# A fused attention and expert-row kernel: another table of places for the interleaved second layer, and the output projection ahead of the z transposes

## The chip, the cores and the metric

One core of a Trainium2 chip runs the whole program. The metric is the device time of one execution in microseconds (us), lower is better; times shown are medians of several runs of the same kernel. The engines are named as in the profile: PE is TensorE (PEld its weight loads), DVE is VectorE, ACT is ScalarE, POOL is GpSimd and SP is SyncE, which here only issues transfers.

## The reference

For x of shape (8, 1024, 256), that is eight sequences ("batches"), two sublayers follow one another. All is float32.

```python
h = layernorm(x) * (1 + ca) + sa
x = x + ga * attn(h)          # 16 heads of 32, both q and k through a softmax over the head's 32 entries,
                              # keys mixed with the key before (smear), causal, half of the heads with a decay,
                              # linear attention: (tril(q k^T * mask) / row sum) v, times silu(p), @ W_out, layernorm
h = layernorm(x) * (1 + cb) + sb
x = x + gb * ffn(h)           # router weight per row; the 127 rows with the largest weights are gathered,
                              # go through rmsnorm, 16-head rope attention among themselves, and a gelu MLP (256-1024-256),
                              # are scaled by their weight and scattered back; the other rows pass through
```

## The kernel before

**Tiles and slots.** Each batch has 1024 rows, worked on as NT = 8 tiles of 128 rows. One tile is one *slot* (`slot_work`, written once for each engine); `batch` runs eight slots. Batch 0 is written out, batches 1 to 6 are a loop, batch 7 is written out. Slot i of batch b does the attention of tile t = 8b + i, begins the layernorms of tile t + 3, and finishes tile t - 1 (its "tail": output projection, layernorm, residual, second layernorm, router weight).

**Order within a slot on PE** (before the change): transposes of q and the smeared keys of this tile; `project_k` of the next tile; `project_vp` of this tile, which waits for `o_n_ready` of the tile before (the banks that it writes were read by DVE's normalisation, L1581); `hook(4i)`; first half of the scores (`scores(0)`, L785); `settle(4i)`; `tail_1` (L770, transposes of the gated output of tile t - 1); the transposes of the keys; `project_q` of the next tile; `z_transpose` (L736); `scores(2)`, the second half of the scores, which waits for `probs_a`, since DVE has to read the first half (L1529) out of the same banks; `hook(4i+1)`; `tail_2` (L777, the output projection of tile t - 1: 8 matmuls of 128x256, called y below); `settle(4i+1)`; the state matmuls (L864, L873); the value matmuls of rows r = 0 and 1 (L881); `hook(4i+2)`; the wait for `probs_b` and the value matmuls of r = 2 and 3; `hook(4i+3)`.

**The other engines.** ACT copies the second scores out of PSUM (L1166), and POOL multiplies them with the causal mask (L587); that is `probs_b`. POOL's queue then goes on with `power` for var3 of the tail (L551), so that a late mask multiply makes the tail's reciprocal root late. DVE's order in a slot: copy of the keys (L1509), softmax of k, `hook(4i)`, gate, first scores (L1529), softmax of q, `ln_2a` (L1383), `hook(4i+1)`, then the tail beginning with the statistics of y (L1451), interleaved with the layernorms of tile t + 3, `tail_d` (L1473, waits for var3's root), and at the end the normalisation `o_n` (L1581); `hook(4i+2)`. `hook(4i+3)` is called on DVE, ACT and POOL near the start of the following slot, but on PE at the end of this one.

**The second sublayer** of batch b - 1 is cut into parts (`ffn(b, part)`) and threaded through the slots of batch b. `PART_AT` says at which place, 0 to 31, each part is called; place 4i + j is `hook(4i+j)` of slot i. The last batch's second sublayer runs after the loop, in the table's order, with nothing beside it. The parts: `wf` to `place` rank the 1024 router weights and find the threshold and each chosen row's slot (`rank0`, `rank1`, `least` are DVE passes over 1024 columns, L1597; `thr` transposes the minimum on PE, L896; `place` gives the one-hot matrix); `index` turns it into row numbers (L907), with which POOL issues three indirect gathers (`gathers`, L642 to L646); `gathered`, `norm`, `hn` normalise the rows; `hnT`, `qkv` (L931), `rope`; `mask`, `mask_sel` (L920) fetch the mask's rows; `scores0/1`, `probs0/1`, `values` (L984) are the attention; `foT`, `wo`, `hn2`, `hn2T`, `w1`, `inner`, `gelu`, `gT`, `w2` the rest, and the scatter comes with `w2`.

**Banks.** All of these parts use PSUM banks 6 and 7, which the slot itself uses for `tail_1`, the key transposes and the state matmuls. Therefore PE calls `settle(b - 1, h)` before it goes back to them: it looks from place h downwards for the nearest part with an entry in `readers` and waits until that part's reader (on ACT or DVE) is done.

Of the kernel before, what the change touches and what calls it, by code (L numbers as in the profile page):

```python
# [67 lines left out]
def after(eng, sem, count):  # L68

    if isinstance(count, int) and count <= 0:  # L70
        return
    eng.wait_ge(sem, count)


def adaln_kernel(nc, x, in_ln_w, in_ln_b, q_ln_w, q_ln_b, k_ln_w, k_ln_b, out_ln_w, out_ln_b,
# [29 lines left out]
    with ctx:  # L105
        def sb(name, shape, dt=F32):
            return ctx.enter_context(nc.sbuf_tensor(name, shape, dt))
# [120 lines left out]
        wf = sb("wf", [P, NT])  # L228
# [4 lines left out]
        thr = sb("thr", [P, 2])  # L233
# [22 lines left out]
        hn = sb("hn", [P, D])  # L256
# [6 lines left out]
        hnT = sb("hnT", [P, DC, P])  # L263
# [8 lines left out]
        foT = sb("foT", [P, DC, P])  # L272
        y1 = sb("y1", [P, D])
        hn2 = sb("hn2", [P, D])
        hn2T = sb("hn2T", [P, DC, P])
# [430 lines left out]
        def _(pe):  # L706
# [32 lines left out]
            def project(i, bank, n):  # L739

                nn = slice(E * n, E * (n + 1))
                for c in range(DC):
                    pe.matmul(ps[:, bank, :], zT[:, i % 2, 0, c, :], Whl[:, 0, c, nn], start=(c == 0), stop=False)  # L743
                    pe.matmul(ps[:, bank, :], zT[:, i % 2, 0, c, :], Whl[:, 1, c, nn], start=False, stop=False)  # L744
                    pe.matmul(ps[:, bank, :], zT[:, i % 2, 1, c, :], Whl[:, 0, c, nn], start=False, stop=False)  # L745
                return pe.matmul(ps[:, bank, :], ones_bf[:], bias3[:, nn], start=False, stop=True)
# [7 lines left out]
            def project_q(t, i):  # L754
                pe.wait_ge(zT_ready, t + 1)
                after(pe, q_shifted, t)
                project(i, 0, 0).then_inc(q_proj, 1)
# [15 lines left out]
            def tail_2(t, keys):  # L773
                pe.wait_ge(ogT_ready, t + 1)
                pe.wait_ge(k_shifted, keys)
                for c in range(EC):
                    mm = pe.matmul(ps[:, 1, 0:D], ogT[:, c, :], Wo_s[:, c, :], start=(c == 0), stop=(c == EC - 1))  # L777
                mm.then_inc(y_psum, 1)
# [14 lines left out]
            def smeared_keys(i):  # L793

                for g in range(G):
                    for r in range(4):
                        q = slice(QUAD * r, QUAD * (r + 1))
                        mm = pe.matmul(ps[q, 3, g * P:(g + 1) * P], key_columns(i % 2, slice(0, P), r, g),  # L798
                                       smear_mix[:, 4 * r + g, :], start=(g == 0), stop=True, skip_group_check=True)
                if i > 0:  # L800
                    end = slice(P - QUAD, P)
                    for g in range(G):
                        for r in range(4):
                            q = slice(QUAD * r, QUAD * (r + 1))
                            mm = pe.matmul(ps[q, 3, g * P:g * P + 1], key_columns((i - 1) % 2, end, r, g),  # L805
                                           smear_e[end, 4 * r + g:4 * r + g + 1], start=False, stop=True,
                                           skip_group_check=True)
                return mm

            def slot_work(b, i, first, last, hook):  # L810
                t = b * NT + i
                more = not (last and i == NT - 1)
                tail = not (first and i == 0)

                pe.wait_ge(k_scaled, t + 1)
                pe.wait_ge(q_exp, t + 1)
                after(pe, copied_b, t)
                for g in range(G):
                    mm = pe.transpose(ps[:, 2, g * P:(g + 1) * P], q_e[:, g * P:(g + 1) * P], ident[:])  # L819
                mm.then_inc(qT_psum, 1)  # L820
                smeared_keys(i).then_inc(kT_psum, 1)
                if more:
                    project_k(t + 1, i + 1)
                project_vp(t, i)
                hook(4 * i)
                pe.wait_ge(ks_ready, t + 1)
                pe.wait_ge(qT_ready, t + 1)
                scores(0).then_inc(scores_a, 1)

                if i > 0:  # L830
                    if not first:
                        settle(b - 1, 4 * i)
                elif not first:
                    pe.wait_ge(s["w2_used"], b)
                if tail:
                    tail_1(t - 1)

                for g in range(G):
                    mm = pe.transpose(ps[:, 6, g * P:(g + 1) * P], ksT[:, g, :], ident[:])
                mm.then_inc(kb_psum, 1)  # L840
                if more:
                    project_q(t + 1, i + 1)
                if not (last and i >= NT - 2):
                    pe.wait_ge(v_ready, t + 1)
                    z_transpose(t + 2)
                pe.wait_ge(probs_a, t + 1)
                scores(2).then_inc(scores_b, 1)
                pe.wait_ge(k_nat_ready, t + 1)
                if tail:
                    pe.wait_ge(ogT_ready, t)  # L850
                hook(4 * i + 1)
                if tail:
                    tail_2(t - 1, t + 2 if more else t + 1)
                if not first:
                    settle(b - 1, 4 * i + 1)

                pe.wait_ge(k_nat_ready, t + 1)
                pe.wait_ge(v_ready, t + 1)
                pe.wait_ge(vd_ready, t + 1)
                for g in range(G):  # L860
                    for r in range(4):
                        q = slice(QUAD * r, QUAD * (r + 1))
                        val = v_dec[:, 4 * r + g, :] if r < 2 else v_aug[:, 4 * r + g, :]
                        mm = pe.matmul(ps[q, 6, g * HV:(g + 1) * HV], k_nat[:, g, q], val, start=True, stop=True)  # L864
                mm.then_inc(u_psum, 1)

                pe.wait_ge(gate_ready, t + 1)
                pe.wait_ge(qd_ready, t + 1)
                after(pe, state_ready, t)
                if not (last and i >= NT - 2):  # L870
                    pe.wait_ge(zT_ready, t + 3)
                for g in range(G):
                    pe.matmul(ps[:, 4 + g // 2, 4 * HV * (g % 2):4 * HV * (g % 2 + 1)], qTd[:, g, :],  # L873
                              Sbd[:, g, :, :].rearrange("p h e -> p (h e)"), start=(g % 2 == 0), stop=False,
                              skip_group_check=True)
                for r in range(4):
                    if r == 2:
                        hook(4 * i + 2)
                        pe.wait_ge(probs_b, t + 1)
                    for g in range(G):  # L880
                        mm = pe.matmul(ps_sums[:, g // 2, 4 * (g % 2) + r, :], probs[:, r, g, :],  # L881
                                       v_aug[:, 4 * r + g, :], start=False, stop=True, skip_group_check=True)
                mm.then_inc(sums_ready, 1)
                hook(4 * i + 3)

            def ffn(b, part):
# [60 lines left out]
                def f_scores(r, bank):  # L947
                    q = slice(QUAD * r, QUAD * (r + 1))
                    for g in range(4):
                        mm = pe.matmul(ps[kk, bank, g * P:g * P + K], qkfT[q, 0, g, 0:K], qkfT[q, 1, g, 0:K],  # L950
                                       start=True, stop=True)
                    return mm

                if part == "scores0":
                    pe.wait_ge(s["fT_ready"], b + 1)
                    pe.wait_ge(s["msel_ready"], b + 1)
                    f_scores(0, 6)
                    f_scores(1, 7).then_inc(s["s_psum"], 1)
                if part == "scores1":
                    pe.wait_ge(s["s_used"], 2 * b + 1)  # L960
# [109 lines left out]
            for part in PARTS:  # L1070
                ffn(B - 1, part)
# [201 lines left out]
        def _(dve):  # L1273
# [549 lines left out]

PART_AT = {3: ["wf"], 4: ["wbc"], 5: ["rank0"], 6: ["rank1", "least"], 7: ["thr"], 8: ["place"], 9: ["index"],
           11: ["gathered"], 12: ["norm"], 13: ["hn"], 14: ["hnT"], 15: ["qkv"], 16: ["rope"], 17: ["mask"],
           18: ["mask_sel"], 19: ["scores0"], 20: ["scores1"], 21: ["probs0"], 22: ["probs1"], 23: ["values"],
           24: ["foT", "plain"], 25: ["wo", "hn2"], 26: ["hn2T"], 27: ["w1"], 28: ["inner", "with_y1"], 29: ["gelu"],
           30: ["gT", "w2"]}  # L1830
PARTS = [part for place in sorted(PART_AT) for part in PART_AT[place]]


def hook_parts(h):
    return PART_AT.get(h, [])

# [30 lines left out]
```

## Time and profile before

| | |
|---|---|
| median of the runs | 1976.76 us (1972.91 to 1978.06, 3 runs) |
| the profiled execution | 1975.51 us, span of its instructions 1973.8 us |
| PE busy | 1598.4 us, 81% |
| DVE, POOL, ACT busy | 1331.2, 931.3, 634.1 us |
| mean granted clock of PE | 0.845 of full speed |

The profile is one execution. Times in its rows are us from the start of the span; the number in front of an engine is the duration, and what stands in square brackets is the time the engine had been idle and who ended it. A batch in the middle of the loop is seen from 773.35 to 1005.22 us: slots 3 to 7 of one batch, then slots 0 to 2 of the next.

### The profile page before, as it was taken

The page shows a single profiled execution, that of the slowest core. Times are in us where ns is not written, and L with a number is a line of the kernel's source. Part 1 is how long each engine was busy: PE and PEld are TensorE (multiplying, and loading weights), DVE is VectorE, ACT ScalarE, POOL GpSimd, SP SyncE. Part 2 cuts the span into 40 slices and gives each one's busy share as a digit, 9 for nine tenths or more (in the row PEclk, how much of TensorE's full clock was granted, in tenths as well). Part 3 has the DMA queues.
Part 4 walks back from the last instruction along what each step waited for, and adds up shares of the span by engine and source line. Part 5 has one row for each costly group of instructions (what it writes and reads, how often), then busy time and mean ns, then how long its engine had stood idle before and what let it go on. Part 6 is the DMA issues. An engine that isn't in the chain of part 4 may idle for free. (4 is left out here: it accounts for less than half of the span.)

```text
span 1973.8 us, 40729 instructions
## 1 busy us (share of the span) xinstructions
PE 1598.4 (81%) x15298; PEld 1181.8 (60%) x15384; DVE 1331.2 (67%) x3412; ACT 634.1 (32%) x1117; POOL 931.3 (47%) x1055
## 2 busy tenths in 40 slices
PE   3599978898779987898788987799788987899244
PEld 1367656676557665676566765576556765576233
DVE  6578777676676866777676766767657777766321
ACT  3233332432333342333324323333323424242120
POOL 3566645455454545445454544545554453644200
PEclk8699988898788988889788987889778998889556
DMA  6001011001010011100110010100101001100000
GB/s 181 19 12 31 23 36 20 28 17 42 8 32 23 18 33 21 33 12 18 36 20 28 17 42 10 30 23 19 38 17 31 15 17 33 31 12 12 16 14 3
DMA packets 66020, 52.97 MB, mean 27 GB/s; under 512 B 32401, under 2 KB 59681, under 8 KB 65825
## 3 DMA queue, kind: packets, MB, share of 16 engines
q1 hardware_dynamic: 40608, 43.77, 7.3%
q0 software_dynamic: 25216, 6.49, 2.0%
q8 instruction: 136, 2.23, 0.5%
q14 instruction: 60, 0.48, 0.1%
HBM read 32.13 MB, written 17.87 MB: 25 GB/s over the span
## 5 line engine op out<-in xcount | busy, mean ns | idle before, releaser
L551 POOL TENSOR_TENSOR rs<-ve,nhalf 128x1 f32<-128x1 f32 x256 | 155.7, 615 | 480.0 <-DVE ve L1369 428.4
L587 POOL TENSOR_TENSOR stage<-stage,causal 128x1024 f32<-128x1024 f32 x64 | 153.5, 2399 | 279.1 <-ACT stage L1166 279.1
L881 PEld LDWEIGHTS ps<-v_aug,stage 128*128 128x128 f32 x2048 | 258.9, 206 | 1.2 <-issue 0.8
L881 PE MATMUL ps<-v_aug,stage 128*128 128x33 f32 x2048 | 258.5, 286 | 0.7 <-POOL stage L587 0.7
L743 PE MATMUL ps<-Whl,zT 128*128 128x512 f16 x512 | 212.4, 415 | 45.4 <-DVE o_n L1581 36.4
L744 PE MATMUL ps<-Whl,zT 128*128 128x512 f16 x512 | 210.1, 410 | 0.0
L745 PE MATMUL ps<-Whl,zT 128*128 128x512 f16 x512 | 207.4, 405 | 0.0
L785 PE MATMUL ps<-qkt 32*128 32x128 f32 x2048 | 154.4, 290 | 34.5 <-DVE stage L1529 34.3
L1129 ACT ACTIVATE qk_e<-qk_e,w_max 128x512 f32<-128x512 f32 x128 | 91.8, 717 | 260.1 <-DVE qk_e L1415 254.4
L785 PEld LDWEIGHTS ps<-qkt 32*128 32x128 f32 x2048 | 129.1, 192 | 59.6 <-DVE stage L1529 39.3
L777 PE MATMUL ps<-Wo_s,ogT 128*128 128x256 f32 x512 | 141.3, 424 | 0.7 <-ACT ogT L1140 0.7
L1407 DVE TENSOR_REDUCE qk_max<-ps 128x16 f32<-128x512 f32 x128 | 87.8, 686 | 59.9 <-remote 54.6
L1509 DVE COPY qkt<-ps 128x512 f32<-128x512 f32 x64 | 44.0, 688 | 118.6 <-PE ps L805 106.1
L777 PEld LDWEIGHTS ps<-Wo_s,ogT 128*128 128x128 f32 x512 | 102.7, 210 | 19.1 <-ACT ogT L1140 1.1
L743 PEld LDWEIGHTS ps<-Whl,zT 128*128 128x128 f16 x512 | 53.1, 104 | 100.5 <-issue 62.0
L1123 ACT ACTIVATE zhl<-z 128x256 f16<-128x256 f32 x64 | 26.7, 417 | 240.5 <-DVE z L1401 240.5
L745 PEld LDWEIGHTS ps<-Whl,zT 128*128 128x128 f16 x512 | 53.7, 105 | 72.0 <-issue 20.5
L798 PE MATMUL ps<-stage,qk_e 128*32 128x128 f32 x2048 | 96.4, 348 | 0.0
L1150 ACT ACTIVATE qkt<-ps 128x512 f32<-128x512 f32 x64 | 38.0, 593 | 176.5 <-PE ps L819 176.5
L1383 DVE SCALAR_TENSOR_TENSOR hbuf<-xt,mv,mod_a 128x256 f32<-128x256 f32 x64 | 70.4, 1099 | 25.4 <-POOL rs L551 23.9
L1166 ACT ACTIVATE stage<-ps 128x1024 f32<-128x1024 f32 x64 | 65.6, 1025 | 67.9 <-PE ps L785 67.9
L571 POOL TENSOR_TENSOR qkt<-qkt,dec_q 128x512 f32<-128x512 f32 x64 | 85.8, 1340 | 2.0 <-ACT qkt L1150 2.0
(311 smaller groups left out, 3619.5 us busy)
## 6 DMA issues: line engine op xcount, KB each, us to landing
xt<-in_L_attn_x_dram SPq DMA_DIRECT2D x64, 128.0 KB, 2.8
out_dram<-ob SPq DMA_DIRECT2D x64, 128.0 KB, 1.7
x_rows<-x SPq DMA_DIRECT2D x64, 128.0 KB, 1.9
mod_b<-mod_rows SPq DMA_DIRECT2D x8, 640.0 KB, 4.2
mod_f<-mod_rows SPq DMA_DIRECT2D x8, 384.0 KB, 4.7
Wf<-in_L_ffn_w_dram SPq DMA_DIRECT2D x2, 1024.0 KB, 10.2
mod_a<-mod_rows SPq DMA_DIRECT2D x8, 256.0 KB, 3.7
big<-in_L_wmod_dram SPq DMA_DIRECT2D x1, 1536.0 KB
```

What stands on the lines that cost most here:

```text
L551: pool.tensor_tensor(dst, src, nhalf[0:dst.shape[0], :], ALU.pow).then_inc(done, 1)
L571: pool.tensor_tensor(qTd, qT, dec_q[:], ALU.mult).then_inc(qd_ready, 1)
L587: pool.tensor_tensor(pb, pb, causal[:, None, :].to_broadcast([P, 2 * G, P]), ALU.mult).then_inc(probs_b, 1)
L743: pe.matmul(ps[:, bank, :], zT[:, i % 2, 0, c, :], Whl[:, 0, c, nn], start=(c == 0), stop=False)
L744: pe.matmul(ps[:, bank, :], zT[:, i % 2, 0, c, :], Whl[:, 1, c, nn], start=False, stop=False)
L745: pe.matmul(ps[:, bank, :], zT[:, i % 2, 1, c, :], Whl[:, 0, c, nn], start=False, stop=False)
L777: mm = pe.matmul(ps[:, 1, 0:D], ogT[:, c, :], Wo_s[:, c, :], start=(c == 0), stop=(c == EC - 1))
L785: mm = pe.matmul(ps[:, 2 + r % 2, g * P:(g + 1) * P], ksT[q, g, :], qT[q, g, :], start=True, stop=True)
L798: mm = pe.matmul(ps[q, 3, g * P:(g + 1) * P], key_columns(i % 2, slice(0, P), r, g), smear_mix[:, 4 * r + g, :], start=(g == 0), stop=True ...
L881: mm = pe.matmul(ps_sums[:, g // 2, 4 * (g % 2) + r, :], probs[:, r, g, :], v_aug[:, 4 * r + g, :], start=False, stop=True, skip_group_che ...
L1129: act.activation(rows, rows, ACT.Exp, scale=w_max[:, n:n + 1]).then_inc((q_exp, k_exp)[n], 1)
L1407: step(dve.tensor_reduce(qk_max[:, n, :], ps[:, n, :].rearrange("p (h d) -> p h d", d=HD), AX, ALU.max))
```

## The change

Two edits. In PE's `slot_work`, `tail_2(t - 1)` (y) moves from behind `hook(4i+1)` to in front of `z_transpose` and `scores(2)`; what it waits for (`ogT_ready`, `k_shifted`) is the same. And `PART_AT` is another: `least`, `thr`, `place`, `index` come one place later, `gathered` to `mask` two places later, `mask_sel` joins `scores0` at 20, `scores1` to `values` come one later, and `foT`, `plain` join `wo`, `hn2` at 25; from `hn2T` (26) on nothing moves. With it goes that `f_scores(0, 6)`, which writes bank 6, no longer waits for the mask's copy out of bank 7.

```diff
@@ slot_work, PE @@
                 if more:
                     project_q(t + 1, i + 1)
+                if tail:
+                    tail_2(t - 1, t + 2 if more else t + 1)
                 if not (last and i >= NT - 2):
                     pe.wait_ge(v_ready, t + 1)
                     z_transpose(t + 2)
@@
                 if tail:
                     pe.wait_ge(ogT_ready, t)
                 hook(4 * i + 1)
-                if tail:
-                    tail_2(t - 1, t + 2 if more else t + 1)
                 if not first:
                     settle(b - 1, 4 * i + 1)
@@ ffn, PE @@
                 if part == "scores0":
                     pe.wait_ge(s["fT_ready"], b + 1)
+                    f_scores(0, 6)
                     pe.wait_ge(s["msel_ready"], b + 1)
-                    f_scores(0, 6)
                     f_scores(1, 7).then_inc(s["s_psum"], 1)
@@
-PART_AT = {3: ["wf"], 4: ["wbc"], 5: ["rank0"], 6: ["rank1", "least"], 7: ["thr"], 8: ["place"], 9: ["index"],
-           11: ["gathered"], 12: ["norm"], 13: ["hn"], 14: ["hnT"], 15: ["qkv"], 16: ["rope"], 17: ["mask"],
-           18: ["mask_sel"], 19: ["scores0"], 20: ["scores1"], 21: ["probs0"], 22: ["probs1"], 23: ["values"],
-           24: ["foT", "plain"], 25: ["wo", "hn2"], 26: ["hn2T"], 27: ["w1"], 28: ["inner", "with_y1"], 29: ["gelu"],
+PART_AT = {3: ["wf"], 4: ["wbc"], 5: ["rank0"], 6: ["rank1"], 7: ["least"], 8: ["thr"], 9: ["place"], 10: ["index"],
+           13: ["gathered"], 14: ["norm"], 15: ["hn"], 16: ["hnT"], 17: ["qkv"], 18: ["rope"], 19: ["mask"],
+           20: ["mask_sel", "scores0"], 21: ["scores1"], 22: ["probs0"], 23: ["probs1"], 24: ["values"],
+           25: ["foT", "plain", "wo", "hn2"], 26: ["hn2T"], 27: ["w1"], 28: ["inner", "with_y1"], 29: ["gelu"],
            30: ["gT", "w2"]}
```

## Rows read from the trace of the kernel before

**Rows 1.** The page's busy time by engine: us, share of the span, instructions.

```profile
PE 1598.4 (81%) x15298; PEld 1181.8 (60%) x15384; DVE 1331.2 (67%) x3412; ACT 634.1 (32%) x1117; POOL 931.3 (47%) x1055
```

**Rows 2.** Windows: slots 3, 4, 5, 6 of one batch, slots 1, 2 of the next.

```profile
core 0: us, PE busy (x) PEld busy (x) DVE busy (x) ACT busy (x) POOL busy (x), PEclk, DMA share, GB/s
773.35:803.87 30.52, 24.54 (x231) 16.42 (x232) 24.42 (x69) 7.20 (x13) 18.54 (x23) 0.89 0.14 30
803.87:833.22 29.35, 25.16 (x267) 19.52 (x268) 21.43 (x60) 11.74 (x18) 13.43 (x17) 0.94 0.09 28
833.22:861.40 28.18, 26.43 (x282) 20.97 (x283) 19.24 (x46) 12.72 (x29) 13.37 (x18) 0.93 0.08 25
861.40:889.54 28.14, 27.86 (x239) 18.61 (x239) 19.85 (x50) 7.17 (x13) 12.37 (x15) 0.83 0.05 15
...
942.93:974.88 31.95, 20.99 (x228) 15.81 (x231) 23.56 (x59) 14.58 (x25) 15.96 (x19) 0.82 0.16 50
974.88:1005.22 30.34, 27.46 (x240) 20.92 (x241) 15.27 (x52) 6.09 (x10) 12.04 (x8) 0.74 0.05 5
```

**Rows 3.** Who waited for whom: PE, whole span.

```profile
PE ps L896 <- DVE thr L1606: 83.0, 8, 10.6
PE ps L743 <- DVE o_n L1581: 36.4, 11, 5.0
PE ps L785 <- DVE stage L1529: 34.3, 24, 2.8
```

**Rows 4.** Timeline, end of slot 1: start, duration, engine, line.

```profile
969.58 0.69 DVE L1581 TENSOR_TENSOR o_n<-ps,den 128x512 f32<-128x512 f32 x1
...
974.64 0.45 PE L896 MATMUL ps<-ident,thr 128*128 128x128 f32 x1 [10.64 <-DVE thr L1606]
```

**Rows 5.** Timeline, batch 0, one slot without parts.

```profile
198.00 0.38 PE L743 MATMUL ps<-Whl,zT 128*128 128x512 f16 x1 [0.82 <-DVE o_n L1581]
...
207.27 2.37 POOL L587 TENSOR_TENSOR stage<-stage,causal 128x1024 f32<-128x1024 f32 x1 [2.76 <-ACT stage L1166]
...
208.08 0.43 DVE L1451 BATCH_NORM_STATS2 bn<-ps 128x6 f32<-128x256 f32 x1 [0.72 <-PE ps L777]
208.55 1.37 DVE L1387 SCALAR_TENSOR_TENSOR hbuf<-hbuf,rs,mod_a 128x256 f32<-128x256 f32 x1
...
211.27 0.48 DVE L1473 SCALAR_TENSOR_TENSOR x<-t,rs,xb 128x256 f32<-128x256 f32 x1
...
216.25 0.69 DVE L1581 TENSOR_TENSOR o_n<-ps,den 128x512 f32<-128x512 f32 x1
```

**Rows 6.** Timeline: the gathers in slot 2 and what slot 3 then waits for.

```profile
997.97 2.64 POOL L642 DMA_INDIRECT x1s<-x_rows,idx_x  x1 [1.42 <-DVE idx_m L1639]
...
1007.32 0.48 DVE L1473 SCALAR_TENSOR_TENSOR x<-t,rs,xb 128x256 f32<-128x256 f32 x1 [4.78 <-POOL rs L551]
...
1013.13 0.59 PE L743 MATMUL ps<-Whl,zT 128*128 128x512 f16 x1 [4.51 <-DVE o_n L1581]
```

**Rows 7.** Groups of PE instructions, 773.35 to 1005.22 (one batch): busy, mean ns, idle before.

```profile
L777 PE MATMUL ps<-Wo_s,ogT 128*128 128x256 f32 x64 | 17.4, 420 | 0.0
...
L984 PE MATMUL ps<-vf,big 127*127 127x17 f32 x32 | 4.2, 278 | 0.0
...
L931 PE MATMUL ps<-Wf_qkv,hnT 128*127 128x512 f32 x4 | 3.5, 1037 | 0.0
```

**Rows 8.** Timeline, slot 5: ogT's copy, then y beside a reader's copy.

```profile
848.07 0.58 ACT L1140 ACTIVATE ogT<-ps 128x512 f32<-128x512 f32 x1
...
850.17 1.89 PE L777 MATMUL ps<-Wo_s,ogT 128*128 128x256 f32 x8
...
850.41 1.01 ACT L1226 ACTIVATE big<-ps 127x1016 f32<-127x1016 f32 x1
```

**Rows 9.** Timeline, end of slot 6: o_n, and vp of slot 7.

```profile
889.43 0.69 DVE L1581 TENSOR_TENSOR o_n<-ps,den 128x512 f32<-128x512 f32 x1
...
892.96 0.38 PE L743 MATMUL ps<-Whl,zT 128*128 128x512 f16 x1
```

## Prediction

> **What bounds the kernel now.** I read the page's head first: PE is busy 81% of the span, DVE 67%, so PE is nearest to being the bound, but a fifth of its span is idle [rows 1]. The windows by slot show where: a slot with parts of the second sublayer takes 28 to 32 us, and the granted clock is not full in any of the six shown; slot 1 is the worst, 31.95 us long with only 20.99 us of PE busy [rows 2]. The waits of PE then name what it stands for: 83.0 us, 8 times, for the threshold that DVE makes; 36.4 us for DVE's o_n; 34.3 us for DVE's read of the first scores [rows 3]. Last come the timelines of the slots in question. The reader is to see in them that PE sets the time of a slot with parts, except where a part's wait or a late o_n stops it, and that a slot without parts is a ring: vp begins when o_n lets it [rows 5].
>
> **The threshold (slots 1 and 2).** Now rank1 and least both run on DVE behind o_n, and PE stands 10.64 us at the end of slot 1 until thr's minimum comes [rows 4]. In the new table only rank1 is there, and PE asks at place 8, behind vp. So PE goes straight on at about 964.0 (974.64 less 10.64): q and key transposes and project_k, about 4 us by the same stretch of other slots, then vp, which needs o_n. That ends at 970.27, whatever the table says, since everything ahead of it on DVE stays [rows 4]; PE stands about 2 us there. Slot 1 shrinks from 31.95 [rows 2] to about 21.5 us: **-10.5**.
> The rest is paid back in part in slot 2. DVE has behind o_n rank1, the key copy, least and four small operations on its result: today rank1, least and the small ones take from 970.27 to about 974.5 [rows 4], so with the key copy between (0.7) thr is ready some 5 us behind o_n. vp takes 3, so PE waits about 2. Then settle(8) wants thr's reader, the comparison GE, which DVE reaches only behind the softmax of k: about 1.5 more. Part place then runs on DVE at 9, beside POOL's mask multiply of 2.37 us [rows 5]; I take it as held up by most of that, so that its one-hot comes about 6.5 us behind PE's counts, while PE, with state and value matmuls between, gets to place 10 in 4: 2.5 more. Against these 8 us in all (o_n's 2 among them) stand what slot 2 loses today: 2.8 us for the first scores, behind the same part (the longest of that row [rows 3]), and the slow clock of 0.74 [rows 2], which cannot get much worse. Slot 2, 30.34 us, becomes about 32.5: **+2** (bounds 0 and +5).
>
> **The gathers (slot 3).** Three indirect issues of some 2.64 us each and their gaps hold POOL for about 8.5 us from 997.97. Today they stand in front of var3's root: DVE waits 4.78 us, o_n is late, and PE stands 4.51 us in slot 3 [rows 6]. At place 10 they come behind the slot's last POOL work, in front of var1's root, qTd, v_dec and the mask multiply of slot 3. In us from vp's start in slot 3, which o_n lets go: og and the indices take POOL 2 us, so it is free at 10.5, and v_dec is ready at 13 (root 0.6, qTd 1.3, v_dec 0.7). PE is there at 10.4 (vp 3, scores 1.1, transposes 1.2, project_q 1.6, y 2, z 0.4, scores 1.1): 2.5 us of waiting in place of 4.51. POOL goes on with xb and the multiply to 16.2 and var3's root to 16.9, and o_n comes 5.7 us behind it [rows 5], at 22.5; project_k of slot 4 is done at about the same time. So vp to vp is 22 to 23.5 us in slot 3, and slot 3 itself 24.5 to 26 with the stand ahead of its vp; it has lost hnT and qkv, whose first four matmuls alone are 3.5 us [rows 7]. Against 30.52 [rows 2]: **-5**. Bounds: -7.5 (waits hidden) and -2.
>
> **Where the work goes (slots 4 to 6).** The same parts now stand closer. Slot 4 gets hnT and qkv and gives mask_sel and scores0 to slot 5, which gives values (4.2 us busy) to slot 6 [rows 7]. Over the three slots PE's work grows by what left slot 3, about 4.5 us: the 3.5 of the row, the rest of qkv and hnT's transposes. New waits: y used to lie between a part at 4i + 1 and settle(4i+1) and covered the reader's latency; in slot 5 y runs from 850.17 while ACT's copy runs from 850.41 [rows 8]. With y gone from there settle(17) waits for qkv's three rope reads (about 1.6), settle(21) for the read of scores1 (1.3, the multiply-add over 1016 columns), the Uc copy stands behind ACT's eight exponentials (1.4), and settle(25) waits for foT's copy and y1 (1.7; `plain` is ahead of it on DVE). In slot 5 y itself waits for ogT, whose copy ends at 848.65; y starts at 850.17 today with z transposes, second scores and the first part ahead of it, some 3.4 us, so it would stand ready at about 846.8 [rows 8]: 1.9. In slot 4 k's shift comes behind norm and hn, so that PE waits about 2.7 for hnT's copy and 1.6 for hn. New waits 12 us; of today's in these slots, for rope, fT's copy and the first scores, about 6 go. 4.5 + 12 - 6: **+10.5** (bounds +6, if half of the waits hide, and +14).
>
> **y ahead of the second scores.** y costs 17.4 / 8 = 2.2 us per slot [rows 7] and fills the wait for the first scores: 34.3 us in 24 waits [rows 3]. Those of slots 2 to 6 are in the sums above; slot 7's is left: **-1**. The same y makes the second scores 2 us later, and with them ACT's copy and POOL's multiply. PE itself loses next to nothing: between the scores and r = 2 lie state and value matmuls of about 3.6 us, as long as copy and multiply together. But the tail does in a slot without parts: the multiply ends at 209.64 today and then at about 211.7; var3's root follows, so tail_d starts at about 212.35 instead of 211.27, and o_n, 5.7 us behind it, is 1.1 us late. That y's statistics no longer wait 0.72 us gives nothing back, since POOL is the later one. vp waits for o_n there [rows 5], so the ring is about 1 us longer. Batch 0 has 7 slots with a tail, of which I take 5 as bound so: **+5**, once. In the others o_n comes well before vp, as in slot 7, 892.96 against 890.12 [rows 9], so 1 us of delay is free; in slot 1 rank0's passes on DVE cover it.
> L1387 takes 1.37 us beside the multiply [rows 5]; in the new order the multiply is later and meets other operations, or place in slot 2. The Trainium skill (GPSIMD Engine Reference, Specifications) says that GpSimd shares its SBUF interfaces with VectorE and contends with its instructions of two SBUF inputs; the trace agrees in that row. By it place in slot 2, with its two-input scans, would be held for the multiply's whole length.
> f_scores(0, 6) ahead of the mask's wait runs while ACT copies; in slot 5 and behind the loop that is under 1 us, taken as 0.
>
> **Sum.** Per batch 1 to 7: -10.5 + 2 - 5 + 10.5 - 1 = -4; slot 0 is unchanged, as its stand is the scatter's. I take -4.5, since slot 1 also loses the slow stretch behind its stand (0.82 of full clock there [rows 2]). Seven times: -32; batch 0: +5; together -27. The profiled execution took 1975.5 us for a span of 1973.8, and the median is 1.25 above it: 1975.5 - 27 = 1948.5, on the median's scale **1950**.
>
> **Rivals.**
> *Dense slots cost little* (0.17): the new waits of slots 4 to 6 hide behind each other. For it: DVE is busy only 19 to 21 us of 28 to 29 there [rows 2]. Against: most readers named stand behind a long operation in their own queue. With +6 for +10.5 and slot 3 at -7: 6.5 us more per batch, about 1905.
> *The clock eats it* (0.19): slots 4 and 5 have 0.94 and 0.93 today, slot 2, with stands of the kind that I expect there, 0.74 [rows 2]. If slots 4 and 5 fell to 0.83, as slot 6 has, a tenth of full speed is lost over 60 us, and slot 6 falls a little too: 4 us per batch slower, 1978, no change. The Trainium skill (TensorE: Matmul & The Clock Gate, Part 1) says that the throttled state is the default and activity releases it; by that, slots 1 and 3 would gain what slots 4 to 6 lose, and the sum would stay near 1950.
> *The late multiply decides* (0.12), the one that ends slower: the tail's delay reaches vp in the slots with parts too. It decides where o_n's slack, 2.8 us in slot 7 [rows 9], is used up, so when the multiply ends more than 3 us later than now against PE. For it: slots 4 and 5 put more DVE work in front of the tail. Against: PE is later there as well. In 5 of 8 slots of 7 batches, 2 us each: 70 us, about 2020; half of it, 1985.
> *y neither gains nor costs, only the table works* (0.07): without batch 0's +5, about 1945.
>
> **How the numbers follow.** My forecast has 0.45, its own range is 1932 to 1966. The range of 8 in 10 reaches to the first rival's time and to the third's half: 1908 to 1988. A measurement of this kernel tells about 0.3% (6 us) from no change. Faster: forecast, first and last rival, and 0.04 of the clock's: 0.73. Same: 0.12 of the clock's. Slower: the late multiply and the rest of the clock's: 0.15.
>
> **What would show it.** The 83.0 us row of PE's waits goes to about 20, and slot 1 to 21.5 us. A wait for o_n of about 2 us appears in slot 2. The wait for the first scores goes to nearly none. PE gets new waits in slots 4 to 6 of 1 to 3 us each for qkv's, scores1's and wo's readers and for hnT's copy. In batch 0 the slot's period goes up by 1 us. It is wrong if slots 4 to 6 together grow by less than 6 or more than 14 us, if slot 2 grows past 35, or if slot 3 stays above 28.

## The result and the profile after

2017.3 us, median of 4 runs (2008.2 to 2042.4), against 1977.3 us (1972.9 to 1978.1) for the kernel before on the same chip: a ratio of 1.019, 95% interval 1.014 to 1.024. It is about 2% slower; the forecast was 1950 and faster. The longest of the four, 2042.4 us, fell in a slower state of the chip, and all ratios here leave such executions out. The profiled execution has a span of 2010.0 us, 36 us more than before.

The page's busy time, in answer to [rows 1]:

```profile
PE 1693.6 (84%) x15384; PEld 1291.1 (64%) x15384; DVE 1316.8 (66%) x3412; ACT 631.6 (31%) x1117; POOL 931.4 (46%) x1055
```

PE is busy 95 us more with the same work. The clock accounts for it: 406 us of PE's busy time lay at half clock (1.2 GHz) before, 598 us after, and half of the difference is 96 us. With that half taken off, PE's work is 1395 us in both. PE's waits, in answer to [rows 3]:

```profile
PE ps L864 <- POOL v_dec L575: 27.7, 13, 4.3
PE ps L926 <- DVE hn L1669: 23.7, 5, 16.9
PE ps L907 <- DVE onehot L1631: 23.0, 8, 4.1
...
PE ps L864 <- DVE rB L1701: 18.5, 7, 2.8
...
PE ps L770 <- ACT hnT L1184: 12.3, 7, 2.2
...
PE ps L896 <- DVE thr L1606: 9.6, 1, 9.6
PE ps L864 <- DVE big L1713: 9.2, 7, 1.3
...
PE ps L743 <- DVE o_n L1581: 6.7, 9, 1.2
...
PE ps L777 <- ACT ogT L1140: 4.5, 4, 1.8
```

The threshold's 83.0 us are 9.6 (one wait, behind the loop), o_n's 36.4 are 6.7, and the row of L785 for the first scores is gone. The new ones are short, under 3 us each; what is longer in these rows, 16.9 us for hn, 4.1 for a one-hot and up to 4.3 for v_dec, was there before the change too. Those on rB (the last read of qkv's product) and big (the read of scores1), both ahead of L864, are settle(17) and settle(21): where y used to be. Windows of slots 3 to 7 of one batch, then slots 1 and 2 of the next, cut where [rows 2] cut:

```profile
core 0: us, PE busy (x) PEld busy (x) DVE busy (x) ACT busy (x) POOL busy (x), PEclk, DMA share, GB/s
779.10:801.00 21.90, 20.57 (x221) 14.97 (x222) 16.39 (x41) 6.09 (x10) 20.14 (x17) 0.88 0.20 26
801.00:839.80 38.80, 31.76 (x248) 24.14 (x248) 28.63 (x84) 11.27 (x18) 17.78 (x24) 0.77 0.09 32
839.80:875.50 35.70, 33.86 (x286) 27.98 (x286) 19.35 (x46) 13.24 (x30) 12.57 (x16) 0.74 0.07 23
875.50:906.00 30.50, 28.84 (x270) 21.36 (x269) 16.57 (x48) 8.18 (x14) 10.56 (x13) 0.93 0.03 10
906.00:936.20 30.20, 25.70 (x246) 19.67 (x245) 22.27 (x51) 10.34 (x15) 16.45 (x19) 0.89 0.08 23
...
961.60:985.20 23.60, 22.22 (x230) 17.17 (x231) 16.63 (x42) 12.55 (x20) 9.78 (x11) 0.86 0.16 57
985.20:1014.40 29.20, 25.06 (x243) 19.55 (x243) 24.84 (x74) 8.03 (x17) 13.32 (x18) 0.85 0.04 10
```

In this batch slots 1 and 3 are 8 us shorter than in [rows 2]; slots 4 and 5 have grown to 38.8 and 35.7 at a mean clock of 0.77 and 0.74, where [rows 2] have 0.94 and 0.93. In slot 5 PE is idle for only 1.84 us of the 35.70 (1.75 in [rows 2]), so what it has grown by is clock. The timeline of slot 5 in the next batch shows where it falls:

```profile
1091.49 0.57 ACT L1140 ACTIVATE ogT<-ps 128x512 f32<-128x512 f32 x1
...
1092.12 1.99 PE L777 MATMUL ps<-Wo_s,ogT 128*128 128x256 f32 x8
...
1095.26 1.59 PE L950 MATMUL ps<-qkfT 32*127 32x127 f32 x16
...
1096.89 1.22 DVE L1713 SCALAR_TENSOR_TENSOR big<-ps,msel 127x1016 f32<-127x1016 f32 x1 [2.34 <-PE ps L950]
...
1098.16 0.24 PE L864 MATMUL ps<-v_dec,k_nat 128*32 128x33 f32 x2 [1.31 <-DVE big L1713]
```

and the same slot in three windows: its first 14 us; then up to L864, the state matmuls, whose product is called U below; and from there to the slot's end:

```profile
1075.20:1089.20 14.00, 13.59 (x147) 10.17 (x146) 5.35 (x11) 3.74 (x7) 5.21 (x6) 0.87 0.13 37
1089.20:1098.20 9.00, 7.57 (x57) 5.03 (x56) 6.00 (x10) 4.96 (x12) 1.63 (x1) 0.88 0.01 2
1098.20:1110.90 12.70, 12.70 (x88) 12.64 (x89) 8.00 (x27) 4.54 (x12) 5.69 (x10) 0.50 0.06 21
```

y runs as soon as ogT is there, the part follows, PE stands 1.31 us for DVE's read, and behind that stand runs 12.70 us without a gap at half clock (0.50). It is so in slot 5 of all seven batches: the clock falls between 0.8 us before and 0.1 us behind the end of the stand.

### The profile page after: what moved, and what is told of

Read it like the earlier page. It is cut to its first block and busy times, and to the rows that moved or that the text cites. A ratio compares the mean times of both kernels' runs of the same rounds, so it can differ in the third digit from the quotient of the medians.

```text
span 2010.0 us, 40801 instructions
## 1 busy us (share of the span) xinstructions
PE 1693.6 (84%) x15384; PEld 1291.1 (64%) x15384; DVE 1316.8 (66%) x3412; ACT 631.6 (31%) x1117; POOL 931.4 (46%) x1055
## 5 line engine op out<-in xcount | busy, mean ns | idle before, releaser
L881 PE MATMUL ps<-v_aug,stage 128*128 128x33 f32 x2048 | 329.1, 326 | 12.5 <-ACT Uc L1173 8.1
L881 PEld LDWEIGHTS ps<-v_aug,stage 128*128 128x128 f32 x2048 | 329.4, 252 | 14.5 <-ACT Uc L1173 8.9
L743 PE MATMUL ps<-Whl,zT 128*128 128x512 f16 x512 | 210.4, 411 | 12.9 <-DVE o_n L1581 6.7
L744 PE MATMUL ps<-Whl,zT 128*128 128x512 f16 x512 | 206.3, 403 | 0.0
L745 PE MATMUL ps<-Whl,zT 128*128 128x512 f16 x512 | 201.9, 394 | 0.0
L785 PE MATMUL ps<-qkt 32*128 32x128 f32 x2048 | 152.3, 284 | 0.0
L785 PEld LDWEIGHTS ps<-qkt 32*128 32x128 f32 x2048 | 127.4, 187 | 22.8 <-issue 15.3
L777 PE MATMUL ps<-Wo_s,ogT 128*128 128x256 f32 x512 | 123.7, 385 | 5.1 <-ACT ogT L1140 4.5
L777 PEld LDWEIGHTS ps<-Wo_s,ogT 128*128 128x128 f32 x512 | 97.6, 192 | 27.4 <-ACT ogT L1140 9.2
L798 PE MATMUL ps<-stage,qk_e 128*32 128x128 f32 x2048 | 102.2, 363 | 0.0
L743 PEld LDWEIGHTS ps<-Whl,zT 128*128 128x128 f16 x512 | 52.8, 103 | 71.1 <-issue 31.1
L746 PE MATMUL ps<-bias,ones_bf 128*128 128x512 bf16 x256 | 97.9, 382 | 0.0
L1117 ACT ACTIVATE zT<-ps 128x512 f16<-128x512 f16 x64 | 38.2, 597 | 175.1 <-PE ps L736 175.1
L557 POOL TENSOR_TENSOR zhl<-z,zhl 128x256 f16<-128x256 f32 x64 | 47.6, 744 | 94.8 <-ACT zhl L1123 94.8
L873 PE MATMUL ps<-Sbd,qkt 128*128 128x132 f32 x512 | 89.3, 327 | 0.1
```

Of the source, the lines that this page charges most:

```text
L785: mm = pe.matmul(ps[:, 2 + r % 2, g * P:(g + 1) * P], ksT[q, g, :], qT[q, g, :], start=True, stop=True)
```

## The experiments

Times are medians; "per batch" and the slots' lengths are means over batches 1 to 6 of the profiled execution, a slot counted from its first q transpose (L819). "Half clock" is time at 1.2 GHz, busy or not; it costs half of itself where PE is busy and nothing where PE is idle. The profiled executions of y_early_slot4, y_early_slot5 and wide_behind are the longest of their four, 12 to 25 us above the median, so their slots show more loss than their medians do. The kernels are variants of the two; only the few lines named are changed.

**1. The halves of the change.** table_only takes the new table and leaves tail_2 at its old place; y_only the reverse; y_late_parts is the kernel after with these conditions at the early and at the old place:

```
-                if tail:
+                if tail and (first or i not in (2, 4, 5, 6)):
...
+                if tail and not ((first or i not in (2, 4, 5, 6))):
+                    tail_2(t - 1, t + 2 if more else t + 1)
```

table_only. 

> The new table with y at its old place behind place 4i+1. Theory 1 (the table's denser slots 4 to 6 push PE to its half clock): still slower than before, 1985 to 2005 us, with 15 us or more at half clock per batch in slots 4 and 5. Theory 2 (moving y is what costs, because it no longer covers the readers that settle waits for and because it makes the mask multiply late): faster than before, 1940 to 1965 us, and batch 0 back at a period of 19.0 us in its undisturbed slots.

y_only. 

> The old table with y moved ahead of the z transposes. Theory 1: within 10 us of before, with batch 0 about 6 us longer and the 34 us of waits for the first scores gone. Theory 2: 2000 to 2020 us, as the changed kernel.

y_late_parts. 

> The changed kernel, but in slots 2, 4, 5 and 6 of batches 1 to 7, which have a part with a reader at place 4i+1, y stays behind that part as it was. Theory 1: 2000 to 2015 us, no better than the changed kernel, since the density stays. Theory 2: 1950 to 1975 us, since y covers qkv's, scores1's, place's and wo's readers again; only batch 0's 6 us stay lost.

Measured: table_only 1916.3 us, 0.970 [0.966, 0.973]; y_only 2030.3, 1.027 [1.023, 1.030]; y_late_parts 1927.2, 0.976 [0.972, 0.981]. So the table alone gains 61 us, an early y costs 53 us on the old table and about 100 on the new one, and 90 of these are in the slots with a PE part at 4i + 1. All three point to y's move (theory 2) and lie outside the times expected by it: the table gains 24 us more than the best of its range, y_late_parts 23 more, and y_only loses 10 more. One batch of before, after and table_only, in this order:

```profile
916.90:1145.30 228.40, 194.42 (x1909) 145.77 (x1920) 161.09 (x420) 76.35 (x134) 113.21 (x125) 0.87 0.09 25
```

```profile
936.20:1171.30 235.10, 210.28 (x1920) 162.20 (x1921) 159.63 (x419) 76.19 (x134) 112.80 (x125) 0.83 0.09 24
```

```profile
891.60:1109.90 218.30, 195.86 (x1908) 145.58 (x1919) 163.46 (x419) 76.11 (x134) 113.36 (x125) 0.89 0.10 26
```

Length less busy time is PE's idle time: 34.0, 24.8 and 22.4 us. The change did take 9.2 us of idle time out of this batch and added 15.9 us of busy time. That is the clock: on the mean of batches 1 to 6, 45.9 us of PE's busy time lie at half clock before, 74.5 after and 44.5 in table_only. From table_only to after idle time grows by 2.4 us and busy time by 14.4.

**2. Single slots.** The condition is `not first and i == 4` (or 5, or 3) for the early place, the old place otherwise.

y_early_slot4. 

> New table; y stands early only in slot 4 of batches 1 to 7, late everywhere else. Theory A (each slot pays for itself: where the reader part at place 4i+1 stands directly ahead of settle(4i+1), y was its cover): slot 4 goes from 28.4 to about 33 us, so 7 x 4.7 = 33 us more than the table alone, about 1949. Theory B (the loss is one of a chain: the delay of slot 4 makes slot 5 late, or slot 5 alone has the loss): slot 4 alone costs under 10 us, 1916 to 1926, or slot 5 grows as well though its own y is late.

y_early_slot5. 

> New table; y stands early only in slot 5 of batches 1 to 7. Theory A (each slot pays for itself): slot 5 goes from 27.7 to about 35.5 us, of which most is half clock, so 7 x 7.8 = 55 us more than the table alone, about 1971, and slot 4 stays at 28.4. Theory B (slot 5's slow stretch needs slot 4's delay ahead of it): slot 5 stays under 30 us, 1916 to 1932.

y_early_slot3. 

> New table; y stands early only in slot 3 of batches 1 to 7, which has no reader part at 4i+1. Theory A (cover): nothing is lost there and the early y takes the stand for the first scores: 1.6 us less per batch as in the kernel with y late in slots 2, 4, 5, 6; 1916 - 11 = 1905. Theory B (an early y is always bad, since it makes the second scores and the tail late): 1916 to 1930.

Measured: 1953.3, 1946.1 and 1905.5 us (0.987, 0.983, 0.964 [0.960, 0.969]). By slots: slot 4 early takes slot 4 from 34.2 to 38.7 us and its half clock from 8.5 to 17.5; slot 5 early takes slot 5 from 28.1 to 34.1, half clock from 3.4 to 11.6. Each of the two grows with its own y moved alone, as theory A had it; slot 4's 37 us in all are near its 33, slot 5's 30 are well under its 55, and the two together make 67 of the 100. Slot 4 is also the least steady place: with y late it takes 34.2 us in table_only and 31.5 in y_late_parts. Slot 3, with no PE part at 13, is 1.8 us longer with y early and slot 4 behind it 2.5 shorter; the total is the 1905 that theory A gave, but not told from table_only's.

**3. Is it the delay or the missing cover?** double_y is y_late_parts with y's matmuls done once more, early, in slots 4 and 5:

```
+                if not first and i in (4, 5):
+                    pe.wait_ge(ogT_ready, t)
+                    pe.wait_ge(k_shifted, t + 2 if more else t + 1)
+                    for c in range(EC):
+                        pe.matmul(ps[:, 1, 0:D], ogT[:, c, :], Wo_s[:, c, :], start=(c == 0), stop=(c == EC - 1))
```

> The kernel with y late in slots 2, 4, 5 and 6 (1927), with y's matmuls done one time more, without a signal, at the early place of slots 4 and 5; the real ones stay late. It asks whether an early y hurts by what it delays (its wait for ogT, the z transposes and second scores behind it) or by what is then missing in front of settle. Cover theory: the missing cover is all, so only the added 2.2 us (or less, where it fills a stand) in 14 slots is paid: 1927 + 14 x 2.2 = 1958 at most, and slot 5 keeps its clock. Lateness theory: at least what the kernel after has, 2017, plus up to 31.

Measured: 1955.4 us, 0.990 [0.987, 0.992]: 28 us more than y_late_parts, 62 less than the kernel after with more work than it. Slots 4 and 5 take 32.7 and 31.7 us, half clock 6.3 and 4.9. The wait for ogT (9.1 us in 7, up to 2.0) and the later second scores are there; they don't bring the clock down. The loss comes from what is missing behind the part, not from what an early y delays.

**4. Is the stand itself the cost?** settle_first is table_only with settle(4i + 1) ahead of tail_2 in slots 4 and 5; y_mid is table_only with tail_2 there between `scores(2)` and the part.

settle_first. 

> New table, y at its old place, but in slots 4 and 5 of batches 1 to 7 settle stands ahead of y and not behind it: y is neither earlier nor fewer, PE only stands for the reader with nothing in between (about 2.6 us in slot 4 and 1.3 in slot 5, as in the kernel after, in place of 0.9 and 0). Theory A (the stand itself is paid, and no more): 3 us per batch, 1916 + 21 = 1937. Theory B (behind an uncovered stand PE runs at half clock, as in the kernel after, which has some 23 us more of half clock in these two slots): 3 us and about half of 23, so 1916 + 7 x 14 = 2014 at most, and over 1960. Theory C (the loss comes from the z transposes, second scores and tail being 2 us later, not from the stand): 1916 to 1930.

y_mid. 

> New table; y in slots 4 and 5 of batches 1 to 7 stands between the second scores and the part at 4i+1: no wait for ogT, but still nothing between the part and settle. The kernel with settle ahead of y (1938) showed that the stand at settle alone costs its own length. In slot 5 an early y has two stands within some 8 us, for ogT (2.0 us) and at settle (1.3 us), before the clock falls. Theory D (it is what stands ahead: two stands close together bring the clock down): with the one for ogT gone, slot 5 stays at 29.5 to 31 us with under 7 us of half clock; slot 4, which has hnT's wait ahead in any order, goes to 37 to 39: about 1916 + 7 x 5.5 = 1955. Theory E (it is what follows: the narrow matmuls of U and the values, without y's wide ones between, don't get PE's clock up again after any stand): slot 5 is 34 us with 13 us of half clock as with the early y: about 1916 + 7 x 10.5 = 1990.

Measured: settle_first 1938.3 us, 0.982 [0.979, 0.986]; y_mid 1940.4, 0.985 [0.981, 0.988]. Both have the same stand of 1.31 us for scores1's reader in slot 5. With y behind the stand the slot takes 30.4 us (half clock 6.8); its windows up to the stand, y, and U to the end:

```profile
1036.10:1055.30 19.20, 16.48 (x189) 12.12 (x189) 12.36 (x24) 8.46 (x18) 9.25 (x12) 0.96 0.09 29
1055.30:1059.00 3.70, 3.70 (x10) 2.51 (x10) 1.34 (x2) 2.29 (x8) 0.74 (x1) 0.50 0.00 0
1059.00:1066.50 7.50, 7.50 (x90) 7.43 (x90) 6.11 (x25) 2.33 (x5) 2.85 (x5) 0.89 0.06 20
```

With y ahead of the part it takes 32.7 (half clock 10.0), though the stand for ogT is gone:

```profile
1033.50:1046.00 12.50, 12.03 (x148) 8.86 (x148) 6.91 (x15) 3.68 (x6) 8.34 (x11) 1.00 0.15 44
1046.00:1054.20 8.20, 6.42 (x54) 4.73 (x57) 6.18 (x12) 4.79 (x12) 2.35 (x1) 1.00 0.01 2
1054.20:1066.70 12.50, 12.50 (x89) 12.46 (x90) 7.99 (x27) 4.53 (x12) 5.01 (x9) 0.52 0.07 22
```

and table_only, with no stand there, from y's end:

```profile
1043.30:1050.00 6.70, 6.70 (x89) 6.66 (x89) 5.37 (x22) 3.98 (x11) 2.37 (x4) 1.00 0.07 22
```

The same 89 instructions take 6.70, 7.50 or 12.50 us. So theory D (two stands close together) falls in slot 5, and E fits: the clock is down behind the stand; with y's matmuls next it is back at 0.89 for the rest of the slot, with U, the state's and the values' alone it stays down for 12 us. E has two limits. In two of y_mid's seven batches the clock stays full for 5 to 6 us behind the stand before it falls, and slot 5 takes 31.1 and 31.9 us there; its total of 1940 is below what either theory expected (1955, 1990). And slot 4 doesn't fit: y_mid leaves it at 34.3 us, no worse than table_only, with stands of 1.5 us at settle(17).

Nor is the stand needed for the clock to fall. In table_only, where PE has no wait over 0.6 us in slot 5, it falls in each of batches 1 to 6 just before y, 3.6 to 3.8 us ahead of y's end, and is back 0.2 to 0.4 us ahead of that end. Here y takes 3.55 us (1.89 in [rows 8], at full clock), and the 6.70 us above follow:

```profile
1039.82 3.55 PE L777 MATMUL ps<-Wo_s,ogT 128*128 128x256 f32 x8
```

In settle_first too it falls just before the stand begins, 1.4 to 3.0 us ahead of its end. So what y behind the part changes is how long the clock stays down; that the stand brings it down isn't shown.

**5. The wide matmuls in the kernel after.** wide_behind is the kernel after and, behind settle(4i + 1) in slots 4 and 5,

```
+                if not first and i in (4, 5):
+                    for c in range(EC):
+                        pe.matmul(ps[:, 6, 0:D], ogT[:, c, :], Wo_s[:, c, :], start=(c == 0), stop=(c == EC - 1))
```

wide_behind_456 has them in slot 6 too; wide_late6 has y at its old place in slot 6 in their stead.

wide_behind. 

> The kernel after, with y's matmuls done once more, without a signal and into U's bank, behind settle in slots 4 and 5 of batches 1 to 7: more work, the same stands for ogT, hnT and at settle. Theory E (the clock falls behind the stand at settle and stays low because only narrow matmuls follow): the wide ones bring it up sooner, slot 5 goes from 35.7 to 31 to 34 us with 7 to 10 us of half clock in place of 18, slot 4 from 38.8 to 35 to 38, in all 1960 to 2005, faster than the kernel after though it does more. Rival F (the stands themselves and their sum are the cost, or the clock doesn't heed what follows): 14 times 1.8 to 3 us more, 2042 to 2060.

wide_behind_456. 

> The kernel after with the extra wide matmuls behind settle in slots 4, 5 and 6. With them in 4 and 5 slot 5 fell from 35.7 to 32.0 us (half clock 18 to 3 to 7 us), slot 4 from 38.8 to 32 or 37, but slot 6 rose from 30.5 to 38.4 us with 20 us of half clock in most batches of the profiled execution. If the slow stretch needs narrow matmuls behind a stand, slot 6 comes down to 31 to 33 too: 1970 to 1990 in all. If the stretch only moves on (to slot 7 or 0), or the wide matmuls don't matter: 2005 or more.

wide_late6. 

> The kernel after with the extra wide matmuls behind settle in slots 4 and 5, and y late in slot 6. Cover theory for slot 6: its y covers settle(25) again, the slow stretch of 38.4 us doesn't come, slot 6 is about 31 us: 1970 to 1995. If slot 6's length is only the stretch handed on from slot 5: still 35 us and more there, 2005 or more.

Measured: 2016.6 us, 1.018 [1.012, 1.023]; 2010.1, 1.017 [1.014, 1.020]; 1998.9, 1.012 [1.008, 1.015]. The first is no faster than the kernel after and between what theory E (1960 to 2005) and rival F (2042 to 2060) expected. Slot 5 of wide_behind_456, up to the end of its stand, the added matmuls, and from U on:

```profile
1066.80:1088.60 21.80, 18.28 (x198) 13.51 (x196) 11.83 (x21) 8.70 (x18) 8.96 (x11) 0.99 0.10 26
1088.60:1092.00 3.40, 3.40 (x8) 2.52 (x8) 3.26 (x12) 1.97 (x7) 1.32 (x2) 0.55 0.00 0
1092.00:1098.70 6.70, 6.70 (x89) 6.65 (x89) 4.22 (x16) 2.57 (x6) 2.20 (x4) 1.00 0.07 22
```

Theory E is shown for this place: 3.4 us of added work turn 12.70 us at half clock into 6.70 at full, and in all three kernels slot 5 has at most 6.8 us of half clock in every batch, where the kernel after has 14.5 to 18.6. On the mean slots 4 and 5 fall from 37.0 and 35.5 to 34.1 and 31.7 in wide_behind_456. But slot 6, 30.4 us in the kernel after, becomes 37.0 in wide_behind, 34.7 with the added matmuls and 32.7 with y late. In wide_behind it takes 38.3 us with 20.5 at half clock in five of batches 1 to 6, and 30.1 with 3.4 in the other one; its only wait for another engine is the 1.0 us for foT, which the kernel after has too. For the most part through this slot the totals, 2010 and 1999, missed what was expected (1970 to 1990, 1970 to 1995); 2010 lies where the rival had it, in which the stretch only moves on or the wide matmuls don't matter. So the slow stretch can be ended at a place, but what decides where the next one falls, and why slot 6 answers to a faster slot 5, is open.

**6. The table.** front_half is table_only with gathered and norm together at 12 and each part from hn on where it was before; table_middle has gathered at 12, norm 13, hn 14, hnT 15, qkv 16 and so on, with y early in slots 2 and 3.

front_half. 

> y late everywhere; of the new table only the front: least at 7, thr at 8, place at 9, index at 10, then gathered and norm together at 12 and everything from hn at 13 on where the table before has it. If the packing of slots 4 to 6 is what the table costs (my term of +10.5, of which the table alone shows about 9 over the three slots): 1916 - 7 x 5 = about 1880, as slot 3 takes back its hnT and qkv. If the gathers' time is what matters (norm and hn at once behind them make PE stand at hnT, 3 us and more in slot 3): 1916 to 1945. By both accounts slot 1 stays at 21.4 us, since the threshold is as in the new table.

table_middle. 

> y early in slots 2 and 3 as in the 1902 us kernel; the table between the two: gathered at 12 alone, norm 13, hn 14, hnT 15, qkv 16, rope 17, mask 18, mask_sel 19, scores0 20, scores1 21, probs0 22, probs1 23, values 24, the rest as in the new one. The kernel with the front half alone had 84 us in slots 4 to 6 in place of 91 to 95, but 35.5 in slot 3, with PE waiting up to 10.4 us for the first scores' reader on DVE. If that wait was norm's, standing at place 12 for the gathers just issued: with norm one place later slot 3 gets back most of it, about 24 to 26 us, and slots 4 to 6 are 86 to 90: 1875 to 1905. If the gathers themselves land later than DVE asks at 13 too: slot 3 stays above 30 and the whole is 1915 to 1945.

Measured: 1947.0 us, 0.987 [0.984, 0.990], and 1966.6, 0.994 [0.992, 0.996]. In both slots 4 to 6 are shorter than in table_only (84.5 and 87.6 us for 94.9), and slot 3 is longer (35.4 and 34.0 for 21.0). Whose wait that is, front_half shows: DVE, then PE:

```profile
DVE fbn L1647 <- DMA x1s<-x_rows,idx_x: 67.0, 8, 10.6
```

```profile
PE ps L785 <- DVE stage L1529: 75.4, 21, 10.4
```

DVE asks for the gathered rows before they have landed (norm's first statistics, L1647; the gather takes 10.0 us from issue to landing), and the first scores' read stands behind it in DVE's queue. In table_middle, which asks at 13, the same wait has 64.9 us in 8 times; in table_only there is one of 10.3 us, behind the loop. In both kernels that is the second of the two cases expected; front_half's total is just outside the 1916 to 1945 given for it, table_middle's 22 us outside its 1915 to 1945. Slot 3 loses more than this wait: its half clock is 16.6 and 20.3 us in the two kernels, 4.7 in table_only. The later places of norm and all behind it are worth more than the dense slots 4 to 6 cost.

**7. The new table with y early in slots 2 and 3.** y_early_slots23 has the new table and y early in slots 2 and 3 alone; slots23_long is the same kernel in more rounds.

y_early_slots23. 

> New table, y early in slots 2 and 3 of batches 1 to 7 alone. Slot 2 has place at 9 ahead of settle(9), slot 3 no part of PE at 13. Cover theory as a rule for every slot with a PE part at 4i+1: slot 2 gets worse, and this is slower than the 1905 of slot 3 alone. If it is only the reader's length that matters (place's reader is two short scans of 32 columns, qkv's and scores1's are long ones): slot 2 goes from 30.3 to 29.2 us as in the kernel after against the one with y late in slots 2, 4, 5 and 6, and this is 1905 - 8 = 1897.

slots23_long. 

> The fastest version so far (new table, y early in slots 2 and 3 of batches 1 to 7 alone) once more, in five rounds, for its interval: 1902 us, ratio 0.963 to 0.968 to the kernel before.

Measured: 1902.3 us, 0.966 [0.963, 0.969], then 1909.8, 0.968 [0.965, 0.970]. It beats both kernels; against the table alone (0.970 [0.966, 0.973]) and against y early in slot 3 alone (0.964 [0.960, 0.969]) the intervals overlap, so what an early y gives in slots 2 and 3 isn't told from nothing. Slot 2 takes 31.8 and 34.1 us in the two profiled executions (32.2 in table_only), which settles neither account of its reader.

## Why the prediction was wrong

By its own terms, mean per batch (before, after, table_only):

- Threshold, slot 1, -10.5: 32.1, 23.9, 21.3 us. With y late it is -10.8; the early y costs 2.6 in this slot, 1.2 of it in a wait for Uc that was not expected in this slot. Slot 2, +2: 29.5, 29.7, 32.2. Inside its bounds. Of its four new waits two came as sized, the one-hot 2.7 us (2.5 said) and GE 1.1 (1.5 said); the 2 us each for o_n and thr came only with y late (1.6 to 3.2 and 0.9). By the term's own figures, 8 us less 2.8, it should have been +5 and not +2, unless 3 us of clock come back, for which no price was given.
- Gathers, slot 3, -5: 28.9, 23.2, 21.0. Right, a little small; the wait for v_dec is 1.3 to 1.9 us (2.5 said). The gathers now stand behind the slot's last POOL work, and o_n comes 0.5 us late where [rows 6] had 4.51:

```profile
1020.08 2.63 POOL L642 DMA_INDIRECT x1s<-x_rows,idx_x  x1 [0.19 <-issue]
...
1036.18 0.48 DVE L1473 SCALAR_TENSOR_TENSOR x<-t,rs,xb 128x256 f32<-128x256 f32 x1
...
1041.99 0.38 PE L743 MATMUL ps<-Whl,zT 128*128 128x512 f16 x1 [0.49 <-DVE o_n L1581]
```

- **Slots 4 to 6, +10.5 (bounds +6 and +14): this step failed.** 85.6, 103.0, 94.9 us: +17.4. It splits into work, waits and clock. PE's work, counted at full clock, grew by 3.0 us (4.5 said), its idle time by 2.7 (12 less 6 said), and its busy time at half clock by 23.6, which is 11.8 us of time, for which the sum had nothing. Four of the stands were sized well: hnT 2.2 (2.7 said), hn 1.7 (1.6), settle(17) 2.6 (1.6), settle(21) 1.3 (1.3); of the other three, 5 us together, ogT's came in one batch of six (1.8), and the one for Uc and the one at settle(25) not at all. They were priced as idle time alone. The half clock is in slots 4 and 5: 34.8 us for 10.2 before, in slot 5 17.9 for 4.6. Here the table alone costs 9.3, y's new place the other 8. The prediction's own sign of being wrong, more than 14 us in these slots, is met.
- **y ahead of the second scores, -1 in slot 7: failed in sign.** 26.9, 30.0, 26.9. The same mechanism as in slot 5: the wait for the first scores is gone (1.2), and gT's for the gelu on DVE (L1744) comes instead (1.6), with 6.8 us of half clock where there was none. I took y's cover as something only the part's own reader needs.
- Batch 0, +5: 157.0 to 162.7 us, and 154.4 to 158.6 in the kernels with y late there. Right, by the chain that was forecast. In answer to [rows 5]:

```profile
203.10 0.38 PE L743 MATMUL ps<-Whl,zT 128*128 128x512 f16 x1 [0.87 <-DVE o_n L1581]
...
212.37 0.43 DVE L1451 BATCH_NORM_STATS2 bn<-ps 128x6 f32<-128x256 f32 x1
212.83 0.48 DVE L1387 SCALAR_TENSOR_TENSOR hbuf<-hbuf,rs,mod_a 128x256 f32<-128x256 f32 x1
214.09 2.34 POOL L587 TENSOR_TENSOR stage<-stage,causal 128x1024 f32<-128x1024 f32 x1 [4.52 <-ACT stage L1166]
...
217.04 0.48 DVE L1473 SCALAR_TENSOR_TENSOR x<-t,rs,xb 128x256 f32<-128x256 f32 x1 [2.42 <-POOL rs L551]
...
222.02 0.69 DVE L1581 TENSOR_TENSOR o_n<-ps,den 128x512 f32<-128x512 f32 x1
```

From vp to the multiply is 10.99 us where it was 9.27; x waits 2.42 for the root behind it; from vp to o_n is 18.92 where it was 18.25. The second statement, L1387, takes 0.48 us now that it doesn't run beside the multiply (1.37 in [rows 5]).

In sum -4.5 per batch was said, and +5.1 came. The table's part alone is -8.9, so the 61 us that it gains are twice the 32 forecast for table and y together: slot 3 gave 3 us more than its term, and slot 0, left at nothing, 2.2. The rival *the clock eats it* named the mechanism and the place, at a chance of 0.19, and stopped at a mean clock of 0.83 in slots 4 and 5; they fell to 0.77 and 0.74. Its price was small even so: a tenth of 60 us is 6 per batch, and it took 4. I took 0.83 from slot 6 of before, a slot that has its y behind the part, and never asked what the clock does once that cover is gone. *The late multiply decides* has the measured time almost to the us (2020) and by luck: outside batch 0 PE waits for o_n 3.2 us in all. The Trainium skill (TensorE: Matmul & The Clock Gate, A second HAM failure mode: psum-queue depth-cycling) tells of a kernel in which short idle stretches between groups of matmuls make the clock swing; the stand of 1.31 us ahead of 12.70 us at half clock agrees, though in table_only the clock falls there without one. That slots 1 and 3 would get back what slots 4 to 6 lose, the rival's reading of the Trainium skill, did not come: slot 1 has 7.3 us less of half clock, but that lay in its stand, where it cost nothing, and of its busy time 6.7 us are at half clock for 4.3 before; slot 3 has 7.4 for 5.4. Of slots 1 to 3 only slot 2 gives back, 3.5 us, where slots 4 and 5 take 25.7.

## What to carry to other kernels

Ahead of a wait for another engine's read, the work that stands there is cover, and it can be worth more than the stand that it hides: ask how long a stretch follows the wait and at what clock it runs, and try the cover behind the wait too, which here cost 3 us per batch, about the stands' own length, and left most of slot 5's stretch at full clock. When a block is moved to fill one wait, look up every place that it leaves, and price what opens there with that stretch at the lower clock. Count half clock only where the engine is busy: before the change 10 us of slot 1's were a stand and cost nothing. Split a change of two halves before believing its sum: here one half gained 3% and the other cost 5.

## What the runs showed of the hardware

A stand of 1.31 us was followed by 11.6 to 12.8 us at half clock, to the slot's end, though in the windows shown the 8 to 9 us ahead of it were at 0.88 to 1.00 and PE had no gap behind it: in the kernel after in all seven batches, in y_mid in five, in y_early_slot5 in six. In the other three the clock fell only 5 to 6 us behind the stand. Without a stand the clock fell at the same place too (table_only), and y's matmuls then ran at half clock, 3.55 us for 1.89. With y's eight matmuls between the stand and the same 89 instructions, the half clock covered y (3.4 to 3.7 us at 0.50 to 0.55), and the 89 ran at 0.89 and 1.00. A stretch of PE work can so take 6.7 or 12.7 us by what stands in front of it. A VectorE statement (L1387) took 1.37 us beside GpSimd's mask multiply and 0.48 ahead of it.
